# A two-layer graph network: node features of layer 0's edges kept in PSUM, weights and x made for both halves of a group at once

## The edit

In layer 0, x stays in two PSUM banks, four tiles at a time, and VectorE reads it there; the products `y` and `d` are written over it and beside it in the same banks. ScalarE's copy of x is gone. A step of weights makes two tiles of each half (two banks), twice a slot, and ScalarE copies both banks in one instruction; x is made twice a slot, for the next group. The first edge matmul (`fc1_of`) uses the first weight bank, in step 1, one group earlier than before. The tiles of a group stand in another order (`tile_at`), and the unit vectors are stored in that order.

```diff
-        w_ps, turned_ps, mapped_ps, sums_ps, x_ps = k.banks[1:3], k.banks[3:5], k.banks[5], k.banks[6], k.banks[7]
+        w_ps, turned_ps, mapped_ps, sums_ps, x_ps = k.banks[0:2], k.banks[2:4], k.banks[4], k.banks[5], k.banks[6:8]
+        both_w_ps = k.psum[0:P, 0:2 * BANK].rearrange("p (u c) -> p u c", u=2)
+        all_x_ps = k.psum[0:P, 6 * BANK:8 * BANK].rearrange("p (t c) -> p t c", c=X_COLS)
...
                 def fc1_of(i, b):
+
+                    last = before(i, b)
                     pe.wait_ge(features[b], (i + 1) * 16)
-                    if due(i) or b:
-                        pe.wait_ge(hid_ready[1 - b], i + b)
-                    nc.tensor.matmul(hid_ps[:, 0:4 * P], fc1[:, :], ef_in[b][:, :], start=True,
+                    if exists(last[0]):
+                        pe.wait_ge(w_ready, half_of(*last, 0) + 1)
+                    nc.tensor.matmul(w_ps[0][:, 0:4 * P], fc1[:, :], ef_in[b][:, :], start=True,
                                      stop=True).then_inc(hid_psum[b], 1)
...
+                def weights(i, b, r):
+
+                    ahead = (i, b) if r == 0 or not inside(*after(i, b)) else after(i, b)
+                    pe.wait_ge(hid_ready[ahead[1]], ahead[0] + 1)
+                    if due(i) or b or r:
+                        pe.wait_ge(w_ready, half_of(i, b, r))
                     for j in (0, 1):
+                        for half in (0, 1):
+                            cols, rows = (2 * r + j) * P, slice(64 * half, 64 * half + 64)
+                            ins = nc.tensor.matmul(w_ps[half][0:P, j * WCOLS:(j + 1) * WCOLS],
+                                                   hid[b][rows, cols:cols + P], fc2[rows, 0:WCOLS],
+                                                   start=True, stop=True)
+                            if j:
+                                ins.then_inc(w_psum[half], 1)
+
+                def nodes_of(i, b, h):
+
+                    if h == 0:
                         pe.wait_ge(window_in[b], (i + 1) * 32)
                         pe.wait_ge(hot_ready, i * 2 + (b + 1))
+                    if due(i) or b or h:
+                        pe.wait_ge(x_used, half_of(i, b, h))
+                    for j in (0, 1):
+                        for half in (0, 1):
+                            cols, rows = (2 * h + j) * P, slice(NEAR * half, NEAR * half + NEAR)
+                            ins = nc.tensor.matmul(x_ps[half][0:P, j * X_COLS:j * X_COLS + CH],
+                                                   hot[b][rows, cols:cols + P], xw[b][rows, :],
+                                                   start=True, stop=True)
+                            if j:
+                                ins.then_inc(x_psum[half], 1)
...
+                def ahead(i, b, q):
+
+                    if q % 2 == 0:
+                        weights(i, b, q // 2)
+                    elif q == 1 and inside(*after(i, b)):
+                        fc1_of(*after(i, b))
...
                         turn(i, b, q)
-                        next_weights(q)
+                        if x_window and q % 2 == 0 and inside(*after(i, b)):
+                            nodes_of(*after(i, b), q // 2)
+                        if inside(i + 1, b):
+                            ahead(i + 1, b, q)
...
+                    if layer == 0:
+                        to = wts[b][:, 4 * r:4 * r + 4, :].rearrange("p (u j) w -> p u (j w)", u=2)
+                        nc.scalar.activation(to, both_w_ps[:, :, 0:2 * WCOLS], ACT.Copy).then_inc(w_ready, 1)
+                        return
...
-                def x_out(i, b, r):
-
-                    tiles = X_ROUNDS[r]
-                    act.wait_ge(x_psum, rounds(i, b, r) + 1)
-                    nc.scalar.activation(xg[b][0:P, tiles[0]:tiles[-1] + 1, :].rearrange("p j c -> p (j c)"),
-                                         x_ps[0:P, 0:len(tiles) * CH], ACT.Copy).then_inc(x_ready, 1)
...
+                    if x_window:
+                        for u in (0, 1):
+                            dve.wait_ge(x_psum[u], n + 1)
+                    X, Y, D = xg[b][0:P, tiles, :], y[:, tiles, :], d[:, tiles, :]
+                    if x_window:
+                        X, Y, D = all_x_ps[:, :, 0:CH], all_x_ps[:, :, CH:X_COLS], all_x_ps[:, :, S_CH:CH]
+                    W, M, e = wts[b][:, tiles, :], msg[b][:, tiles, :], vec_in[b][:, tiles, :]
...
-                    tt(M[:, :, 96:160], W[:, :, W_SV:W_DOT], X[:, :, 0:S_CH], ALU.mult)
-                    tt(D, V, bc(e, 3, V_CH), ALU.mult)
-                    tt(Y, V, bc(W[:, :, W_CROSS:WCOLS], 2, 3), ALU.mult)
-                    tt(M[:, :, 0:S_CH], W[:, :, W_SS:W_VV], X[:, :, 0:S_CH], ALU.mult)
-                    tt(MV[:, :, :, 0:32], V, bc(W[:, :, W_VV:W_SV], 2, 3), ALU.mult).then_inc(level, 1)
+                    tt(MV[:, :, :, 0:32], V, bc(W[:, :, W_VV:W_SV], 2, 3), ALU.mult)
+                    tt(Y, V, bc(W[:, :, W_CROSS:WCOLS], 2, 3), ALU.mult).then_inc(level, 1)
+                    tt(M[:, :, 0:192].rearrange("p g (h c) -> p g h c", h=2)[:, :, :, 0:S_CH],
+                       bc(X[:, :, 0:S_CH], 2, 2),
+                       W[:, :, 0:192].rearrange("p g (h c) -> p g h c", h=2)[:, :, :, 0:S_CH], ALU.mult)
                     reached(1)
+                    tt(DD, V[:, :, 0, :], bc(e[:, :, 0], 2, V_CH), ALU.mult)
+                    tt(D[:, :, 1:3, :], V[:, :, 1:3, :], bc(e[:, :, 1:3], 3, V_CH), ALU.mult).then_inc(level, 1)
...
+                    tt(DD, DD, D[:, :, 2, :], ALU.add).then_inc(x_used, 1)
+                    dve.wait_ge(x_used, n + 1)
                     tt(M[:, :, 64:96], DD, W[:, :, W_DOT:W_CROSS], ALU.mult).then_inc(messages[b], 1)
```

More of the change, by code:

```diff
@@ L52 @@
 SUMS = 2 * 97
-X_ROUNDS = ((4, 5), (6, 7), (0, 1), (2, 3))
+X_COLS = 256
 NEAR = 64
@@ L188, with tile_at, plus, inside @@
 CHUNKS = 4
+def tile_at(layer, place):
+    if layer:
+        return place
+    return 4 * (place // 2 % 2) + 2 * (place // 4) + place % 2
+def plus(i, b, n):
+    return i + (b + n) // 2, (b + n) % 2
+def inside(i, b):
+    return not isinstance(i, int) or 0 <= 2 * i + b < GROUPS
 class Setup:
@@ L206, in __init__ @@
         self.sq = sb("sq", [P, EC * 3])
+        self.by_place = [sb(f"by_place{b}", [P, EC * 3]) for b in (0, 1)]
         self.ss, self.nrm, self.inv = (sb(name, [P, EC]) for name in ("ss", "nrm", "inv"))
@@ L225, in __init__ @@
         self.squared, self.summed, self.norm = sem("squared"), sem("summed"), sem("norm")
-        self.dve_step, self.unit, self.stored = sem("dve_step"), sem("unit"), sem("rhat_stored")
+        self.dve_step, self.unit = sem("dve_step"), sem("unit")
+        self.stored = [sem(f"rhat_stored{b}") for b in (0, 1)]
         self.filled, self.mask, self.dst_in = sem("filled"), sem("masks"), sem("dst_in")
@@ L262, in sync_rhat @@
         sp.wait_ge(self.unit, c + 1)
-        sp.dma_start(self.k.rhat[:, self.chunk(c)], self.ea[:, c, :]).then_inc(self.stored, 16)
+        sp.dma_start(self.k.rhat[:, self.chunk(c)], self.by_place[c % 2][:, :]).then_inc(self.stored[c % 2], 16)
     def sync_last(self, sp):
-        sp.wait_ge(self.stored, 16 * CHUNKS)
+        for b in (0, 1):
+            sp.wait_ge(self.stored[b], 16 * CHUNKS // 2)
     def gpsimd_first(self, pool):
@@ L422, in vector_units @@
         dve.wait_ge(self.dve_step, c + 1)
-        self.nc.vector.tensor_tensor(v, v, bc(self.inv[:, :], 2, 3), ALU.mult).then_inc(self.unit, 1)
+        v = v.rearrange("p (g t) i -> p g t i", t=G)
+        inv = self.inv[:, :].rearrange("p (g t) -> p g t", t=G)
+        by_place = self.by_place[c % 2][:, :].rearrange("p (g t i) -> p g t i", t=G, i=3)
+        if c > 1:
+            dve.wait_ge(self.stored[c % 2], 16)
+        for q in range(4):
+            t = tile_at(0, 2 * q)
+            ins = self.nc.vector.tensor_tensor(by_place[:, :, 2 * q:2 * q + 2, :], v[:, :, t:t + 2, :],
+                                               bc(inv[:, :, t:t + 2], 3, 3), ALU.mult)
+        ins.then_inc(self.unit, 1)
     def vector_windows(self, dve, part):
@@ L905, in edge_phase @@
             e0_all = sb("e0_all", [P, GROUPS * G])
-        y = sb("y", [P, G, 3, V_CH])
-        d = sb("d", [P, G, 3, V_CH])
+        y = sb("y", [P, G, 3 * V_CH])
+        d = sb("d", [P, G, 3 * V_CH])
         dd = sb("dd", [P, G, V_CH])
@@ L953, in edge_phase @@
         sums_psum, sums_ready = sem("sums_psum"), sem("sums_ready")
+        x_used = sem("x_used")
         if layer == 0:
             hot_ready = sem("hot_ready")
-            x_psum, x_ready = sem("x_psum"), sem("x_ready")
+            x_psum = sems("x_psum")
             rows_in, window_in = sems("rows_in"), sems("window_in")
@@ L965, in edge_phase @@
         summed = [added[0][3], added[1][3]]
-        w_filled, one_hots = w_psum[0], w_ready[0]
+        w_filled, one_hots = w_psum[0], w_ready
         if layer == 1:
@@ L1010, in program, with load_indices, load_features @@
             def program(x_window):
[L1011 to L1017, removed]
```

(187 more changed lines are left out.)

34 lines of the change are left out of this document (9 added, 25 removed).

## The computation

```python
w = relu(edge_feature @ W_fc1) @ W_fc2              # 64 -> 64 -> 224 per edge
w0, w1, w2, w3, w4 = split(w, [64, 128, 160, 192])
xs, xv = s[dst], v[dst]                             # 64 scalars, 32 vectors of the node
out0a = w0 * xs
out0b = w3 * einsum('emi,ei->em', xv, sh1) * INV_SQRT3
out1a = (w1 * xs)[:, :, None] * sh1[:, None, :]
out1b = w2[:, :, None] * xv
out1c = w4[:, :, None] * cross(xv, sh1) * INV_SQRT2
agg = segment_sum(concat(out0a, out0b, out1a, out1b, out1c), src) / 32
out = agg_s @ W_out_s + skip_s, einsum(agg_v, W_out_v) + skip_v   # then silu and gates
```

## Baseline

| what | value |
|---|---|
| time, median of 3 (lowest, highest) | 5730.5 us (5724.43, 5731.95) |
| profiled execution, its span | 5731.62 us, 5729.8 us |
| busy over the span: PE, DVE, ACT, POOL | 4988.7, 4230.9, 2938.5, 4314.5 us |
| busy in 1000 to 2000 us (layer 0): PE, DVE, ACT, POOL | 977.52, 795.26, 733.29, 848.79 us |
| granted clock of TensorE in 1000 to 2000 us | 1.00 |
| busy in 3500 to 5600 us (layer 1): PE, DVE, ACT, POOL | 1699.26, 1460.62, 479.25, 1491.90 us |

### Its profile

How to read it: one execution, slowest core, us unless ns; L and a number is a source line. 1 busy time by engine, 2 the same in 40 slices (tenths; PEclk the granted TensorE clock), 3 DMA queues, 4 the chain that set the end, 5 groups by cost and what they waited for, 6 DMA issues and landing times. The chain is left out here.

```text
span 5729.8 us, 165972 instructions
## 1 busy us (share of the span) xinstructions
PE 4988.7 (87%) x54556; PEld 4161.2 (73%) x54556; DVE 4230.9 (74%) x9948; ACT 2938.5 (51%) x8755; POOL 4314.5 (75%) x3297
## 2 busy tenths in 40 slices
PE   4899999999999999999999983688888888888884
PEld 2688888888888888888888872566666666666663
DVE  6677787777778877777787766577766666776766
ACT  3577777777777777777777754222222222222221
POOL 3388888888888888888888881677777777777773
PEclk8899999999999999999999996899999999999997
DMA  7477777766676766767777665444444444444444
GB/s 246 97 140 119 119 119 119 119 116 117 117 119 119 119 119 117 117 116 119 119 119 119 119 91 186 106 102 101 101 101 101 101 101 101 101 101 101 101 100 141
DMA packets 661358, 671.37 MB, mean 117 GB/s; under 512 B 211354, under 2 KB 595570, under 8 KB 661300
## 3 DMA queue, kind: packets, MB, share of 16 engines
q0 software_dynamic: 312160, 305.25, 35.8%
q1 hardware_dynamic: 349140, 365.45, 22.5%
HBM read 449.05 MB, written 221.31 MB: 117 GB/s over the span
## 5 line engine op out<-in xcount | busy, mean ns | idle before, releaser
L1177 POOL DMA_INDIRECT acc<-e_outs,e_slot x1600 | 2737.8, 1711 | 604.6 <-issue 267.2
L1212 POOL DMA_INDIRECT e_xg<-table,e_idx x1600 | 1529.5, 956 | 665.4 <-issue 513.6
L1234 PE MATMUL psum<-fc,e_hid 64*125 64x224 f32 x3200 | 819.8, 376 | 78.1 <-ACT e_hid L1459 63.9
L1309 PE MATMUL psum<-e_mapped,e_same 125*125 125x194 f32 x3200 | 739.3, 352 | 13.4 <-ACT e_outs L1512 7.1
L1499 ACT ACTIVATE e_mapped<-psum 125x448 f32<-125x448 f32 x800 | 435.4, 544 | 543.6 <-PE psum L1297 543.6
L1575 ACT ACTIVATE e_mapped<-psum 128x480 f32<-128x480 f32 x200 | 114.2, 571 | 1130.2 <-PE psum L1400 1082.7
L1234 PEld LDWEIGHTS psum<-fc,e_hid 64*125 64x125 f32 x3200 | 529.3, 184 | 226.2 <-issue 219.4
L1755 DVE TENSOR_TENSOR e_msg<-e_xg,psum 125x1024 f32<-125x1024 f32 x200 | 244.3, 1221 | 586.1 <-DMA e_xg<-table,e_idx 304.8
L1309 PEld LDWEIGHTS psum<-e_mapped,e_same 125*125 125x125 f32 x3200 | 498.9, 186 | 242.6 <-issue 192.9
L1240 PE MATMUL psum<-e_xw,e_hot 64*125 64x160 f32 x3200 | 649.1, 323 | 0.0
L1283 PE MATMUL psum<-ident,e_msg 125*128 125x125 f32 (+1 forms) x4800 | 646.2, 270 | 0.0
(11 more groups left out here) (191 smaller groups left out, 10160.6 us busy)
## 6 DMA issues: line engine op xcount, KB each, us to landing
e_ef<-in_ef SPq DMA_DIRECT2D x400, 250.0 KB
e_keyrow<-in_src_row SPq DMA_DIRECT2D x200, 500.0 KB
e_row_of<-in_dst_row SPq DMA_DIRECT2D x400, 125.0 KB
nodes_acc<-acc SPq DMA_DIRECT2D x54, 480.0 KB, 5.8
acc<-e_outs,e_slot POOLq DMA_INDIRECT x1600, 3.7
e_xg<-table,e_idx POOLq DMA_INDIRECT x1600
acc<-e_mapped SPq DMA_DIRECT2D x200, 96.0 KB
e_xw<-table SPq DMA_DIRECT2D x400, 40.0 KB
```

What stands on the lines that cost most here:

```text
L1177: pool.indirect_dma_start(k.acc[layer][j % ACCS], bass.IndirectOffsetOnAxis(ap=slot[b][:, j:j + 1], axis=0), outs[b][:, j, :], None, compu ...
L1212: pool.indirect_dma_start(xg[b][:, j, :], None, k.table[layer], bass.IndirectOffsetOnAxis(ap=idx_in[b][:, j:j + 1], axis=0)).then_inc(gath ...
L1234: return nc.tensor.matmul(w_ps[q % 2][0:P, j * WCOLS:(j + 1) * WCOLS], hid[b][half:half + 64, cols:cols + P], fc2[half:half + 64, 0:WCOLS] ...
L1309: ins = nc.tensor.matmul(sums_ps[0:P, j * SUMS:(j + 1) * SUMS], same[b][:, 2 * q + j, :], row, start=True, stop=True)
```

## A guess before measuring

GpSimd and TensorE were both taken to fill layer 0's 16.13 us per group. About 15.4 us plus 0.1 for the round trip gave 15.5, 0.63 x 200 = 126 us less: 5605 us, range 5530 to 5700.

## Timing with the edit

The kernel now needs 26.5% more time.

The changed kernel takes 7244.88 us (7239.2 to 7248.04) against 5728.88 us of the kernel before on the same chip: ratio 1.2646, 95% interval [1.2624, 1.2668]. It is 26% slower, far outside the predicted range.

What follows compares the result with a forecast made beforehand.

Steps and rivals of the forecast that it cites:

- the term for the new round trip: Layer 0, TensorE's x refill to VectorE's products and back: VectorE's 3.19 us idle per group pays; 0.1 us allowed.
- TensorE's own work: TensorE in layer 0: pairing saves 0.42 us, no wait for ScalarE 0.32; about 15.4 us a group left.
- The other side: Layer 0: TensorE stands at each x refill, losing 0.4 us twice a group; 16.2 us, 5745 us; slower 0.15.
- The wait for the hidden layer: TensorE in layer 0: hidden layer made one group ahead removes the wait for ScalarE, 0.32 us per group.
- weights paired with weights, x with x: TensorE in layer 0: passes paired by kind cost 3.64 us a group instead of 4.06, 0.42 less.
- VectorE's products: VectorE in layer 0: work stays near 13 us; PSUM and SBUF operands have the same slope and start cost.
- Scatters were to get shorter: GpSimd in layer 0: most products read one operand from PSUM, so scatters, 1714 ns on average, are stretched less.
- A term that was mis-sized even without the ring: GpSimd in layer 0: about two thirds of the scatters' stretch goes; eight need 8 x (1.60 + 0.305) = 15.2 us.

## Looking back

### Why the prediction was wrong

The prediction was 5605 us (5530 to 5700), faster; the kernel took 7244.9 us against 5728.9. The main cause is a ring of orders that the change closes in the edge phase of layer 0. TensorE used to make x, the gathered node features, two groups ahead; now it makes x one group ahead, the second half of it just before the first sum of an earlier group. That sum needs the finish, two VectorE instructions that complete that group's mapped messages, and VectorE comes to the finish only after it has worked through that very half of x. TensorE therefore stands 6.14 us in every group. With the finish put between the two halves of products, and nothing else changed, the kernel took 5678.8 us, 0.9% less than the kernel before.

**The step that failed** was the term for the new round trip, from TensorE's refill of x to VectorE's products and back: that VectorE's 3.19 us of idle time per group pays for it, with 0.1 us allowed. It cost 8.9 us a group: 6.14 of waiting and 2.76 that the lower clock took. Idle time on one engine pays for a round trip only if the work can be done in that time in the order in which it stands. I followed x from the refill to the products and back to the refill, and did not ask what else in TensorE's order waits for work that stands behind the products on VectorE. The sum, per group in us: TensorE's own work 14.91, wait 6.14, lower clock 2.76, together 23.81, where the period before was 16.13. The 2.76 is what is left over in this sum, but the kernel with the wait filled, below, gives 2.74 by itself. 200 x 7.68 = 1536 us, against 1516 measured.

**The other side was named at the wrong place.** I gave as the strongest way to a slower kernel that TensorE stands at each x refill, 0.4 us twice a group. The matmuls that make x never stood: their idle time is 0.2 us at most. The wait was 6 us long and lay at the sum.

**The clock was left out.** TensorE's granted clock from 1000 to 2000 us was 1.00 before and 0.79 after. After 6.14 us of idling TensorE runs at the lower of its two levels (1.2 of 2.4 GHz; granted clock 0.50 from 2020.40 to 2026.80 us, right behind one such wait) and does its sums in 1.66 us where they take 0.92 at the full one. With the wait filled by 25 matmuls of a constant per group the clock stayed at 1.00 and the kernel took 6697.5 us: the lower clock cost 547 us, more than a third of the loss. The Trainium skill's page "TensorE: Matmul & The Clock Gate" describes the same in its section "HAM oscillation — how this bites in real kernels", for a kernel that waits for a DMA in each turn: the wait makes every turn begin throttled. This trace agrees, with the 0.50 behind the wait.

**What was right.** TensorE's own work did fall: it was put at 15.4 us a group and took 14.91 at the full clock. The wait for the hidden layer (0.32 us) is gone, and weights paired with weights, x with x, gained more than the 0.42 us I gave. Before, x and weights of two tiles took 0.95 us from their first matmul to the next sum:

```profile
2003.63 0.45 PE L1234 MATMUL psum<-fc,e_hid 64*125 64x224 f32 x1
...
2004.58 0.92 PE L1309 MATMUL psum<-e_mapped,e_same 125*125 125x194 f32 x4
```

Now those of four tiles take 1.50 (x starts at 2005.02 us, the next sum at 2006.52), which is 0.8 us less per group of eight tiles. VectorE's products cost about the same with an operand in PSUM (384 elements 551 ns before, 558 after).

**Right in part by luck.** Scatters were to get shorter because most products read one operand from PSUM, and they took 1576 ns on average in the slow kernel, 1714 before. But from 1000 to 2000 us 209 of the slow kernel's 335 scatters began while VectorE stood idle, and only 80 during a product with an operand in PSUM. Where VectorE is busier again, with the finish moved, they took 1663 ns.

**A term that was mis-sized even without the ring.** I took two thirds of what a scatter takes over 1.54 us as gone, and so eight scatters as 8 x (1.60 + 0.305) = 15.2 us. With the finish moved 123 of the 174 ns over 1.54 us were still there: the scatters took 15.89 us a group with their gaps, and that was the kernel's period: GpSimd, not TensorE, sets it. What counts is the VectorE instruction that runs when a scatter begins. One that began 0.40 us into the 1.20 us comparison of keys (two inputs in SBUF) took 2.22 us, one that began during products with an operand in PSUM 1.54. In that kernel, from 1000 to 2000 us, the 193 scatters that began during a product with an operand in PSUM took 1.54 us on average, and the 46 that began during the second instruction of the finish, both inputs in SBUF, 2.00 us: to the 1.54 came all but 0.11 to 0.13 us of what was left of that instruction. The comparison and the finish keep both inputs in SBUF, and so most of the stretching stayed. The Trainium skill's page "SBUF — State Buffer", section "Who interferes with whom", states that a VectorE instruction with two SBUF inputs contends with a GpSimd instruction that reads SBUF, and that one with at most one SBUF input does not, outside the "2-port perf modes". These rows agree; no run here varied it by itself.

### What to carry to other kernels

When a change shortens how far ahead a buffer is filled (here x, from two groups ahead to one), write the program orders of both engines side by side and look for a ring: a fill on one engine, the work on the other that needs it, what stands behind that work, and who on the first engine waits for it before the next fill. Idle shares of the engines do not show such a ring; after the change it shows as two engines that wait for each other in turn (here TensorE 6.1 us and VectorE 11 us a group). The cure is the order: here it was enough to move the work that another engine waits for ahead of the work that needs the new fill (7244.9 to 5678.8 us).

### What the runs showed that I had not expected

A shorter wait can win nothing. With VectorE's one-hot (0.40 us) made after the finish, and so out of the path to the sum, the wait of TensorE fell from 6.14 to 5.72 us, yet the kernel took 7245.1 us against 7244.9, because the stretch at the lower clock behind the wait grew from 6.4 to over 7 us. The same move made with the wait filled (by 23 matmuls) and the clock at 1.00 took the kernel from 6697.5 to 6618.5 us, the full 0.40 us in each of 200 groups. And work added to an idle engine can make a kernel faster: 25 matmuls per group that nobody reads took it from 7244.9 to 6697.5 us.
